# Layer-norm statistics assembled on POOL, two normalisations moved to DVE, and LSTM input and forget terms fused into one operation

### What does this kernel compute?

```python
h = jnp.maximum(_layernorm(x), 0.0)            # (x - mean) / sqrt(var + 1e-5)
x = x + _L0_gnn_ref(h, adj, adj, ...)          # gated graph convolution
h = jnp.maximum(_layernorm(x), 0.0)
x = x + _L1_gnn_ref(h, W, adj, bias)           # three products by parts of adj
h = jnp.maximum(_layernorm(x), 0.0)
x = x + _L2_gnn_ref(h, adj, Wg0, ..., bhh)     # two graph convolutions, then LSTMs:
#   for p in 1..4: windows of p nodes; an LSTM over the p nodes of each window;
#     c = sigmoid(f) * c + sigmoid(i) * tanh(g);  h = sigmoid(o) * tanh(c)
#     the last hidden state of a window replaces its last node
h = jnp.maximum(_layernorm(x), 0.0)
x = x + _L3_gnn_ref(h, adj, W, a)              # attention over the 128 nodes
```

### What does the change do?

- Norms 0 (but for the first two graphs of chain 0), 1, 2 and 3: the four aggregates and the two small operations of DVE go. POOL combines the statistics of the even and odd halves that BATCH_NORM_STATS2 leaves in six operations (df, sq, vm, sm, sc, va) of 4 or 8 elements a partition, ahead of its power and its product.
- The normalisation of norms 1 and 3 goes from ACT to DVE, as a tensor_scalar by graph without relu. The relu is applied by the ACT copy that comes later in any case (h1H; hT of attention), and by the DVE operation that forms the remainder (h1L).
- In a cell step with s > 0, (i+1)g and (f+1)c become one DVE operation of twice the columns (igfc). It waits for the forget gate. The tiles are laid out side by side for it, and the cell state moves.
- A small tile of factors (parts) is filled at the start, and PLAN gets other numbers for all steps; for chain 3, outb of the front now comes ahead of those of chains 1 and 2 on PE.

```diff
--- before.py
+++ after.py
@@ -60,7 +60,7 @@
             if s:
                 pe += [at + "rig", at + "rfo"]
         act += [at + "i", at + "g"] + ([at + "f"] if s else []) + [at + "o", at + "tc"]
-        dve += ([at + "ig", at + "fc"] if s else []) + [at + "c", at + "h"]
+        dve += ([at + "igfc"] if s else []) + [at + "c", at + "h"]
         if last and stage == "lstm":
             dve += [at + "H", at + "L"]
     return dict(zip(("pe", "act", "dve"), (pe, act, dve)))
@@ -71,18 +71,18 @@
 STEPS = {
     "const": {
         "pe": ["warm1", "warm0", "colsum"],
-        "act": ["fh0", "semH", "Wg0H", "W1H", "W2H"],
-        "dve": ["warm", "fst", "fag", "identr", "out0", "half", "in0", "out1", "fve", "in1", "a_out", "ebH", "ebL",
-                "colsum", "rsL", "a_in", "biasH", "biasL", "gb", "W4H", "bgH", "bgL", "w2", "w2r", "W3H", "gbIF",
-                "gbO", "w2b", "maskr", "w1", "w1r"],
-        "pool": ["zero", "ident", "ones", "frs", "fnb", "sem1", "dg", "sem0", "semL", "Wg0L", "W1L", "W4L", "W2L",
-                 "W3L"],
+        "act": ["fh0", "semH", "W1H", "Wg0H", "W2H"],
+        "dve": ["warm", "half", "fst", "fag", "fve", "in0", "out0", "ebH", "in1", "out1", "ebL", "parts2", "parts",
+                "identr", "a_out", "a_in", "colsum", "rsL", "bgH", "biasH", "biasL", "W4H", "gb", "gbO", "maskr",
+                "bgL", "w2", "W3H", "gbIF", "w1", "w1r", "w2r", "w2b"],
+        "pool": ["zero", "ident", "ones", "frs", "fnb", "sem1", "sem0", "dg", "semL", "W4L", "W2L", "Wg0L", "W3L",
+                 "W1L"],
     },
     "front": {
         "pe": ["outb", "inb", "hT", "in", "gates", "out", "z0", "z1", "z2", "z3", "sem"],
-        "act": ["h0", "hT", "tanh", "u1", "h1", "h1H", "z0", "z1", "z2", "z3", "h2"],
-        "dve": ["st0", "ag0", "ve0", "gz", "g", "e", "u", "x1", "st1", "ag1", "ve1", "h1L", "x2", "st2", "ag2", "ve2"],
-        "pool": ["rs0", "nb0", "rs1", "nb1", "rs2", "nb2"],
+        "act": ["h0", "hT", "tanh", "u1", "h1H", "z0", "z1", "z2", "z3", "h2"],
+        "dve": ["st0", "gz", "g", "e", "u", "x1", "st1", "h1", "h1L", "x2", "st2"],
+        "pool": ["df0", "sq0", "vm0", "sm0", "sc0", "va0", "rs0", "nb0", "df1", "sq1", "vm1", "sm1", "sc1", "va1", "rs1", "nb1", "df2", "sq2", "vm2", "sm2", "sc2", "va2", "rs2", "nb2"],
     },
     "gcn": {"pe": ["q", "w0", "w1", "w2"], "act": ["qH", "y0", "hin"], "dve": ["qL", "y1", "hinL"]},
     "lstm": lstm_names("lstm"),
@@ -90,9 +90,9 @@
     "last": lstm_names("last"),
     "att": {
         "pe": ["h", "hT01", "hT23", "wh01", "wh23", "z", "aT01", "aT23", "num01", "num23"],
-        "act": ["h301", "h323", "hT01", "hT23", "wh01", "wh23", "p01", "p23", "aT01", "aT23"],
-        "dve": ["x3", "st3", "ag3", "ve3", "ee", "lr", "n0", "nm", "r01", "out01", "r23", "out23"],
-        "pool": ["wh1", "rs3", "nb3"],
+        "act": ["hT01", "hT23", "wh01", "wh23", "p01", "p23", "aT01", "aT23"],
+        "dve": ["x3", "st3", "h301", "h323", "ee", "lr", "n0", "nm", "r01", "out01", "r23", "out23"],
+        "pool": ["wh1", "df3", "sq3", "vm3", "sm3", "sc3", "va3", "rs3", "nb3"],
     },
 }
 
@@ -105,166 +105,171 @@
...
-            "outb": (9414, 8946, 16199, 19587), "inb": (9882, 13468, 16667, 20911),
...
+            "outb": (7939, 12663, 16939, 8874), "inb": (8406, 13131, 17407, 18622), "hT": (9732, 14455, 18182, 22546),
...
@@ -332,6 +337,7 @@
         zero = sb("zero", [P])
         maskr = sb("maskr", [P], F32R)
         half = sb("half", [GB])
+        parts = sb("parts", [GB, 2])
         warm = sb("warm", [COLS], BF16)
 
 
@@ -370,9 +376,10 @@
         hinH, hinL = hH, hL
         z_flat = [t[:, :, :, :].rearrange("p b k d -> p (b k d)") for t in z]
         ti, tg, to = ([t[:, k * COLS:(k + 1) * COLS] for t in z_flat] for k in range(3))
-        tc, c2 = per_chain("tc", [COLS]), flat_of(e2)
-        ig, fc = ([t[:, k * COLS // 2:(k + 1) * COLS // 2] for t in u2] for k in range(2))
-        tf, hs = ([t[:, k * COLS // 2:(k + 1) * COLS // 2] for t in flat_of(e1)] for k in range(2))
+        tc, c1 = per_chain("tc", [COLS]), flat_of(e2)
+
+        tif, tgc, igfc = ti, tg, u2
+        hs = [t[:, COLS // 2:COLS] for t in flat_of(e1)]
         y0, y1 = ([t[:, :].rearrange("p (b n) -> p b n", b=GB) for t in tiles] for tiles in (tg, tc))
         H = u1
         H2 = [t[:, :, :, :].rearrange("p k b d -> p (k b) d") for t in u1_pair]
@@ -396,9 +403,10 @@
 
         def flat_phases(t, lo, hi):
             return t[:, lo:hi, :, :].rearrange("p j b w -> p (j b w)")
-        ti2, tg2, to2, tc2, c22 = ti[0::2], tg[0::2], to[0::2], tc[0::2], c2[0::2]
-        ig2, fc2 = u2[0::2], u2[1::2]
-        tf2, hs2 = flat_of(e1)[0::2], flat_of(e1)[1::2]
+        n2 = 2 * GB * (P // 3)
+        tif2, tgc2 = ([t[:, 0:2 * n2] for t in z_flat[k::2]] for k in range(2))
+        igfc2 = [t[:, 2 * n2:4 * n2] for t in z_flat[1::2]]
+        to2, tc2, hs2 = to[0::2], tc[0::2], flat_of(e1)[1::2]
         x3, ah = x1, h
         ahT = [t.rearrange("p (b n) -> p b n", b=GB) for t in ti]
         nm, n0 = per_chain("nm", [GB]), per_chain("n0", [GB])
@@ -499,13 +507,35 @@
 
             def norm_scale(what, stage, c, tag, done):
 
+
+                of = span_of(graphs_of(tag, c))
+                even, odd = st[c][:, of, 1:3], st[c][:, of, 4:6]
+                if what == "df":
+                    pool.wait_ge(*after(stage, "dve", c, "st" + tag))
+                    g.tensor_tensor(ve[c][:, 1, of], even[:, :, 0], odd[:, :, 0], ALU.subtract).then_inc(done, 1)
+                if what == "sq":
+                    pool.wait_ge(*after(stage, "pool", c, "df" + tag))
+                    g.tensor_tensor(ve[c][:, 0, of], ve[c][:, 1, of], ve[c][:, 1, of], ALU.mult).then_inc(done, 1)
+                if what == "vm":
+                    pool.wait_ge(*after(stage, "pool", c, "sq" + tag))
+                    g.tensor_scalar(ve[c][:, 0, of], ve[c][:, 0, of], 0.25, EPS, ALU.mult, ALU.add).then_inc(done, 1)
+                if what == "sm":
+                    pool.wait_ge(*after(stage, "dve", c, "st" + tag))
+                    g.tensor_tensor(mv[c][:, of, :], even, odd, ALU.add).then_inc(done, 1)
+                if what == "sc":
+                    pool.wait_ge(*after_const("dve", "parts", "parts2"))
+                    pool.wait_ge(*after(stage, "pool", c, "sm" + tag))
+                    g.tensor_tensor(mv[c][:, of, :], mv[c][:, of, :], parts[:, of, :], ALU.mult).then_inc(done, 1)
+                if what == "va":
+                    pool.wait_ge(*after(stage, "pool", c, "sc" + tag))
+                    g.tensor_tensor(ve[c][:, 0, of], ve[c][:, 0, of], mv[c][:, of, 1], ALU.add).then_inc(done, 1)
                 if what == "rs":
                     pool.wait_ge(*after_const("dve", "half"))
-                    pool.wait_ge(*after(stage, "dve", c, "ve" + tag))
-                    scale(c, graphs_of(tag, c)).then_inc(done, 1)
+                    pool.wait_ge(*after(stage, "pool", c, "va" + tag))
+                    g.tensor_tensor(rs[c][:, of], ve[c][:, 0, of], half[:, of], ALU.pow).then_inc(done, 1)
                 if what == "nb":
                     pool.wait_ge(*after(stage, "pool", c, "rs" + tag))
-                    shift(c, graphs_of(tag, c)).then_inc(done, 1)
+                    g.tensor_tensor(nb[c][:, of], mv[c][:, of, 0], rs[c][:, of], ALU.mult).then_inc(done, 1)
 
             def const(step, c, done):
                 if step == "ones":
@@ -544,7 +574,7 @@
                     g.tensor_tensor(WihL[:, k, :], WihT[:, k, :], WihH[:, k, :], ALU.subtract).then_inc(done, 1)
 
             def front(step, c, done):
-                if step[:2] in ("rs", "nb"):
+                if step[:2] in ("df", "sq", "vm", "sm", "sc", "va", "rs", "nb"):
                     norm_scale(step[:2], "front", c, step[2], done)
 
             def att(step, c, done):
@@ -585,18 +615,24 @@
                         ins.then_inc(done, 1)
                     else:
                         stats(src, c, graphs).then_inc(done, 1)
-                if what == "ag":
-                    dve.wait_ge(*after(stage, "dve", c, "st" + tag))
-                    aggregates(c, graphs).then_inc(done, 1)
-                if what == "ve":
-                    dve.wait_ge(*after(stage, "dve", c, "ag" + tag))
-                    mean_and_var(c, graphs).then_inc(done, 1)
+
+            def normed(dst, src, stage, c, tag, done, graphs):
+
+                dve.wait_ge(*after(stage, "pool", c, "nb" + tag))
+                for b in graphs:
+                    ins = v.tensor_scalar(dst[c][:, b, :], src[c][:, b, :], rs[c][:, b:b + 1], nb[c][:, b:b + 1],
+                                          ALU.mult, ALU.add)
+                ins.then_inc(done, 1)
 
             def const(step, c, done):
                 if step in ("W3H", "W4H"):
                     p = int(step[1])
                     dve.wait_ge(loaded["wih"], 16)
                     v.tensor_copy(WihH[:, p - 1, :], WihT[:, p - 1, :]).then_inc(done, 1)
```

(114 more changed lines are left out.)

### Where does the old version spend its time?

How to read it: one execution, slowest core, us unless ns; L and a number is a source line. 1 busy time by engine, 2 the same in 40 slices (tenths; PEclk the granted TensorE clock), 3 DMA queues, 4 the chain that set the end, 5 groups by cost and what they waited for, 6 DMA issues and landing times.

```text
span 157.5 us, 2879 instructions; the slowest of 8 cores (156.4 to 157.9 us)
## 1 busy us (share of the span) xinstructions
PE 146.8 (93%) x929; PEld 122.6 (78%) x929; DVE 124.0 (79%) x431; ACT 120.6 (77%) x321; POOL 30.3 (19%) x54
## 2 busy tenths in 40 slices
PE   6989989699999999999999999899999998989991
PEld 2455556598899998889899988689899998756681
DVE  2594999879957172886998698987697999898994
ACT  3068789996795829988997676845979999989980
POOL 1193155032653008300000000000000032133000
PEclk9999999999999999999999999999999999999999
DMA  3688910000000000000000000000000000000125
GB/s 79 171 195 188 305 52 6 0 0 0 0 6 0 0 0 6 0 0 0 4 0 0 0 2 0 4 0 2 0 0 4 0 0 4 0 0 2 33 77 158
DMA packets 7183, 5.12 MB, mean 32 GB/s; under 512 B 768, under 2 KB 6144, under 8 KB 7168
## 3 DMA queue, kind: packets, MB, share of 16 engines
q1 hardware_dynamic: 7168, 4.94, 11.8%
HBM read 3.89 MB, written 1.05 MB: 31 GB/s over the span
## 4 chain that ended last, share of the span: by engine, by line
PE 59%; ACT 14%; DVE 13%; DMA 5%; POOL 3%; SPq 2%; issue 2%; DVEq 0%; POOLq 0%; ACTq 0%
PE bank L1103 14%; PE bank L1089 7%; PE bank L1097 7%; PE bank L1091 7%; DMA xin<-in_x 5%; ACT h L846 4%; PE bank L1056 3%; ACT z L907 3%; PE bank L1064 2%; PE bank L1083 2%; PE bank L1078 2%; POOL rs L494 2%; PE bank L1045 2%; DVE xin L833 2%; DVE st L565 2%
## 5 line engine op out<-in xcount | busy, mean ns | idle before, releaser
L907 ACT ACTIVATE z<-bank,gb 128x128 f32<-128x128 f32 (+3 forms) x102 | 42.2, 459 | 8.2 <-PE bank L1103 5.1
L1103 PE MATMUL bank<-e,WhhT 128*128 128x128 f32 (+2 forms) x160 | 29.5, 331 | 0.1
L494 POOL TENSOR_TENSOR rs<-ve,half 128x4 f32<-128x4 f32 (+1 forms) x17 | 17.2, 1011 | 53.4 <-DVE ve L576 46.0
L1103 PEld LDWEIGHTS bank<-e,WhhT 128*128 128x128 f32 x160 | 23.3, 191 | 3.8 <-DVE e L774 0.3
L1089 PE MATMUL bank<-hH,WihH 128*128 128x256 f32 (+2 forms) x72 | 22.1, 324 | 0.2 <-ACT z L907 0.2
L846 ACT ACTIVATE h<-x,nb,rs 128x128 f32<-128x128 f32 x48 | 20.0, 486 | 2.7 <-POOL nb L498 2.7
L1091 PE MATMUL bank<-hH,WihL 128*128 128x256 f32 (+2 forms) x72 | 20.5, 299 | 0.0
L1097 PE MATMUL bank<-hL,WihH 128*128 128x256 f32 (+2 forms) x72 | 17.0, 300 | 0.0
L1089 PEld LDWEIGHTS bank<-hH,WihH 128*128 128x128 f32 x72 | 13.6, 189 | 1.1 <-ACT z L907 0.6
L1091 PEld LDWEIGHTS bank<-hH,WihL 128*128 128x128 f32 x72 | 13.6, 189 | 0.5
L846 ACT ACTIVATE h<-xin,nb,rs 128x128 f32<-128x128 f32 x16 | 6.7, 483 | 7.2 <-POOL nb L498 7.1
(11 more groups left out here) (143 smaller groups left out, 341.4 us busy)
## 6 DMA issues: line engine op xcount, KB each, us to landing
xin<-in_x SPq DMA_DIRECT2D x8, 128.0 KB, 5.8
WihT<-in_wih_t SPq DMA_DIRECT2D x1, 1024.0 KB, 11.5
out<-xin SPq DMA_DIRECT2D x8, 128.0 KB, 1.8
WhhT<-in_whh_t SPq DMA_DIRECT2D x1, 768.0 KB, 9.0
rows_bc<-in_rows SPq DMA_DIRECT2D x1, 320.0 KB, 6.3
mats<-in_sem_gcn_w SPq DMA_DIRECT2D x1, 320.0 KB, 9.6
graph_t<-in_graph SPq DMA_DIRECT2D x1, 256.0 KB, 5.2
attW<-in_att_w SPq DMA_DIRECT2D x1, 64.0 KB, 8.2
```

What stands on the lines that cost most here:

```text
L494: return g.tensor_tensor(rs[c][:, of], ve[c][:, 0, of], half[:, of], ALU.pow)
L907: return a(dst, src, ACT.Tanh, bias=gb[:, p - 1, which:which + 1], scale=(1.0 if which == G else 0.5) * (1.0 if p == 1 else 0.5))
L1103: ins = mm_(dst, weights[:, which * P:(which + 1) * P], x_, start=False, stop=True, skip_group_check=True)
```

### How fast was the old version?

| | |
|---|---|
| time, median of 3 runs | 161.16 us (160.3 to 161.32) |
| the profiled execution's own time | 159.68 us |
| its span (page / slowest core) | 157.5 us / 157.9 us |
| busy share PE, DVE, ACT, POOL | 93%, 79%, 77%, 19% |
| busy us PE, DVE, ACT, POOL | 146.8, 124.0, 120.6, 30.3 |
| chain that ended last | PE 59%, ACT 14%, DVE 13%, DMA 5%, POOL 3% |
| 50 to 60 us, busy us PE, DVE, ACT | 10.00, 4.80, 6.48 |
| 110 to 120 us, busy us PE, DVE, ACT | 9.82, 8.15, 7.86 |
| 150 to 158 us (8 us), busy us PE, DVE, ACT | 4.40, 5.48, 3.54 |

### Faster or slower?

Slower: a run takes 3.7% more time than it did.

The changed kernel takes 166.16 us (165.84 to 166.59) against 161.24 us before in the same comparison: ratio 1.037, 95% interval 1.032 to 1.041. It is slower, and outside the range of the prediction.

What follows compares the result with a forecast made beforehand. PE, busy 146.8 of 157.5 us, left room only at the two ends. Front -0.9, middle +0.5, ACT's load -1.5 and the last chain's statistics +0.6 made -1.3 us net: 159.9 us predicted, range 157.5 to 162.9.

Steps and rivals of the forecast that it cites:

- the change can't act on a stretch where PE is full: From 50 to 60 us PE is busy without a gap and DVE has 4.80 us of work: nothing can be shortened there.
- the latency of a norm: Each norm's statistics: 1.7 us more on POOL, 1.0 less on DVE, so +0.7 us, up to 1.5 with handovers.
- DVE's relief: DVE loses 62 aggregates and 30 small operations, about 14.7 us; with normalisations gained and cells fused, 8 us lighter in all.
- ACT's relief: ACT loses 32 normalisations of 0.41 us each and becomes 13 us lighter.
- the price of a normalisation: One graph's normalisation on DVE, shown by no row, estimated at 0.20 to 0.29 us; 6.4 to 9.2 us for 32.
- the front gains 0.9 us: At the front, relieved DVE gives back about 0.9 us, less than PE's idle time there.
- ACT's load gives back 1.5 us in the attention: Before and in the attention, where ACT is busy 9.69 us from 130 to 140 us, its lighter load saves 1.5 us.
- the fused cell costs 0.5 us: In the middle, a cell's later sum makes PE wait near 95 and 112 us, costing 0.5 us in total.
- The side named as the strongest way to slower: POOL's handovers, DVE's reordered work delaying PE in front, and later LSTM sums give 163.2 us; slower by over 1%: chance 0.23.

### Why was the prediction wrong?

**The main cause.** Each of the three parts of the change makes a step come later that PE's next products wait for, and what it takes off the other engines buys nothing. Each alone, in the order of the kernel before, makes it slower: putting the statistics together on POOL takes 169.5 us (ratio 1.059), normalising on DVE 166.5 us (1.034), the fused cell 160.9 us against 159.8 (1.008). All three in that order take 177.5 us (1.108). The new order of the steps makes up for 7 of these 10.8 points, and the measured 1.037 is what is left. The order is no gain in itself: with none of the three parts it takes 168.0 us (1.048). Within the new order, taking POOL's part out again gives 163.95 us (1.025), so POOL directly accounts for 1.2 of the 3.7 points there, all in the attention. The other 2.5 belong to the new order with the normalisations on DVE and the fused cell together. How they divide between the order and the two parts was not measured.

**The sum against the trace.** The prediction had -0.9 us for the front, +0.5 for the LSTM in the middle, and -1.5 and +0.6 for the attention: -1.3 in all. Core 0 measured +3.6, +0.4 and +1.9. The front and the attention came out the other way, and only the middle came out as said.

**Right: the change can't act on a stretch where PE is full.** From the last LSTM input to the first residual sum of the attention core 0 took 53.1 us before and 53.5 after. Losses of the front are passed on there unchanged.

**Right in size, wrong in use: the latency of a norm.** The prediction gave POOL's six operations +0.7 us a norm, up to 1.5 with handovers; it is 1.3 (3.84 us from the statistics' end to the shift's end, 2.50 before). But it then charged it once, for the last chain, at 0.6 us. Each chain of graphs passes four norms, one after the other, and four chains share one in-order POOL, which is taken for 3.1 us by each norm (rs of two norms in a row start at 140.46 and 143.55 us on core 0). With POOL's part alone ACT waits for POOL 15 times and 18.6 us, not 7 times and 9.2 us, PE waits for the normalised tiles for 7.0 us, not 1.3, and the front, with three of the four norms, ends 6.2 us later. The Trainium skill, page Perfetto Trace Analysis, section Optimizing GPSIMD Operations, says "Prefer implementations on other engines where possible"; this case agrees, as both kernels with the six operations on POOL are slower than their twins without, by 5.9% and by 1.2%.

**Wrong: DVE's relief.** The prediction took 14.7 us off DVE and reckoned it 8 us lighter in all (its own terms give 8.5 to 11.3). It became 2.0 us lighter (124.0 to 122.0). The 14.7 was count times mean duration, 62 x 0.157 + 30 x 0.166, but short operations overlap in the record: the 64 aggregates have a mean of 0.157 us, which would be 10.0 us, and a busy time of 6.1 us, and the two small operations of a norm overlap each other as well. With the statistics on POOL alone DVE's busy time on core 0 fell from 123.8 to 116.8 us: the real relief is 7.0 us. The Trainium skill, page Perfetto Trace Analysis, section Optimizing Scalar/DVE Operations, says that an instruction's fixed data-access overhead is about twice as long in the profiled latency as it keeps the engine busy, as the write acknowledgement overlaps with the next instruction; the trace agrees, with four aggregates in 0.38 us, not 4 x 0.157 = 0.63. ACT's relief was put at 13 us, and ACT lost 10.6.

**Mis-sized: the price of a normalisation.** Estimated at 0.20 to 0.29 us; measured 0.341 us, and four in a row 1.11 us. Normalising on DVE alone raised DVE's busy time on core 0 from 123.8 to 131.8 us, by 8.0, inside the estimate of 6.4 to 9.2 for all 32, as these overlap too. But that is more than the 7.0 us that the statistics took away, and with them DVE gets a duty that it can't fulfil until POOL is done: in the changed kernel it stands idle for 3.8 us ahead of these operations on the slowest core, where nothing of the other chains can pass. The fused cell took 1.6 us off DVE when alone (123.8 to 122.3), and the prediction had 3.0.

**Wrong: the front gains 0.9 us.** It lost 3.6. With normalising on DVE alone, DVE is busy for 18.87 of 20 us from 20 to 40 us and PE gets through 85 matmuls there, from 107: the front has no room on DVE, and 5.4 us of relief on ACT are worth nothing there. With the statistics on POOL alone DVE is the one relieved (15.3 us of work in these 20 us, from 18.3), and PE still gets through only 90 matmuls: there ACT waits for POOL, and PE for ACT.

**Wrong: ACT's load gives back 1.5 us in the attention.** ACT did get lighter, 5.2 us of work from 140 to 150 us where it had 9.8 on core 0, but its place on the chain that ended last was taken by POOL and DVE (ACT from 14% to 8% of the span, POOL from 3% to 19%, DVE from 13% to 18%), and the attention took 1.9 us more. The norm through POOL and DVE is no shorter than the one through ACT: 4.98 us from the end of the statistics to the last normalisation, and 4.17 before. Of the 1.9 us POOL's part has 1.5: with the statistics back on DVE the attention takes 29.2 us, still 0.4 more than before.

**Right in size for the changed kernel: the fused cell costs 0.5 us.** The middle took 0.4 us more. But the price hangs on the order: alone, in the old one, the fused cell costs 1.2 us in the LSTM (54.3 us, 53.1 before). The mechanism was named, the sum comes later; besides, the first half now waits for the forget gate, where it ran beside it before.

**Left out: the order.** Nearly every start number of the table changed, and the prediction priced none of it. Chain 2's and 3's first residual sums start at 31.2 and 41.4 us on core 0. They started at 28.0 and 37.4 before, and they start at 31.8 and 42.3 in the new order without any of the parts. What in the order does this stays open. One collision is seen: beside a 1.37 us subtraction of POOL at 28.5 us, four products of DVE with two SBUF inputs take 2.16 us, and without it they take 1.14. But moving three such subtractions behind the front's norms gives 164.8 us (ratio 1.031, interval 1.027 to 1.034, which overlaps the 1.032 to 1.041 of the changed kernel), and the two sums still start at 30.4 and 40.5 us, so it is a small part at most.

The side named as the strongest way to slower (dependent operations on POOL, DVE's reordered work, later sums; 163.2 us) had the mechanisms, and too small a price for them.

### What carries over to other kernels?

Before work is moved, ask of each stretch who waits for whom: an engine with a 19% share can be the one that the chain can't spare, and moving work to it lengthens every pass of every chain through its queue. Count the cost of short operations by a run of them in a row, or by the engine's whole busy time with and without them, not by count times mean: here count times mean gave 14.7 us for the statistics, and DVE's whole busy time fell by 7.0. When a change comes with a new order of all steps, measure the parts in the old order and the order without the parts: here the parts cost 10.8% and the order 4.8%, and the two together only 3.7%.

### What did the runs show of the hardware?

POOL's and DVE's operations can hold each other up when both read SBUF and DVE's has two SBUF inputs. A 4-element addition of POOL that takes 0.20 us otherwise took 0.62 us while DVE made the residual sum from two SBUF tiles, and ended with it (core 0, changed kernel; the first line is an undisturbed one, beside DVE's statistics, which read one tile):

```profile
19.73 0.20 POOL L531 TENSOR_TENSOR ve<-ve,mv 128x4 f32<-128x4 f32 x1
...
22.73 0.69 DVE L760 SCALAR_TENSOR_TENSOR x<-u,xin 128x512 f32<-128x512 f32 x1
22.86 0.62 POOL L531 TENSOR_TENSOR ve<-ve,mv 128x4 f32<-128x4 f32 x1
```

It works the other way too: four products of DVE with two SBUF inputs took 2.16 us beside a 128x512 subtraction of POOL, and 1.14 us where that subtraction ran elsewhere. The Trainium skill, page SBUF — State Buffer, section Who interferes with whom, states that a DVE instruction with two SBUF inputs contends with a GpSimd instruction that reads SBUF; these rows agree. So many small operations on POOL are also many chances to be held up by the busiest engine of the front: the six cost 0.19 to 0.20 us each when undisturbed, and their means are 0.21 to 0.28.

What a lower granted clock of PE costs can be read between the cores of one execution. In the new order without any of the parts, PE of core 0 had 0.44 us of work in the us from 136 and none in the next; from 139 to 142 us its granted clock was 0.50 to 0.54, which is the lower of its two levels (1.2 GHz, the other is 2.4), and at 143 us it was full again. Six cores had such a stretch there (a mean of 0.91 from 130 to 150 us), two did not (1.00): the attention took 32.0 to 32.1 us on the six and 30.9 on the two. So the stretch at 1.2 GHz, which came right after PE's wait, goes with 1.1 us more. In the changed kernel six cores had such a stretch between 20 and 40 us (core 0: 0.50 from 28 to 30 us, after an us from 26 with 0.17 us of work), and their spans were the shorter ones, so there it doesn't explain the loss.
